# Half of the expert units move into the pass of their own routing, and every engine's order is laid out anew

**Trace summary.** The page is one execution under the profiler, slowest core; times in us unless marked ns, Lnnn a source line. Parts: engine busy times, 40 slices in busy tenths (PEclk is TensorE's granted clock), DMA queues, the critical chain, the costliest instruction groups (busy, mean ns, idle before and its releaser), DMA issues.

```text
span 798.3 us, 21098 instructions
## 1 busy us (share of the span) xinstructions
PE 691.5 (87%) x5954; PEld 570.9 (72%) x5954; DVE 674.6 (85%) x2519; ACT 599.1 (75%) x2610; POOL 210.9 (26%) x296
## 2 busy tenths in 40 slices
PE   0376788999989999999989899999989899989896
PEld 0355667787868777777868787777868787767665
DVE  7755798989898998989898998989898998977674
ACT  2563889788787969788787969788787979786552
POOL 7012031132323232132323232132323231231314
PEclk9865999999999999999999999999999999999799
DMA  6503343323342323223332323223332323221200
GB/s 182 173 2 107 98 116 95 86 76 108 93 108 79 106 63 83 86 72 105 92 106 79 106 70 83 85 67 105 92 106 79 106 77 90 59 81 28 67 1 27
DMA packets 79338, 68.68 MB, mean 86 GB/s; under 512 B 12985, under 2 KB 79297, under 8 KB 79297
## 3 DMA queue, kind: packets, MB, share of 16 engines
q1 hardware_dynamic: 79296, 68.20, 30.7%
HBM read 13.38 MB, written 4.19 MB: 22 GB/s over the span
## 4 chain that ended last, share of the span: by engine, by line
PE 68%; DVE 13%; ACT 9%; issue 6%; SPq 1%; DMA 1%; POOL 1%; POOLq 0%; ACTq 0%; DVEq 0%
PE bank L1423 23%; PE bank L1285 11%; PE bank L1297 10%; ACT space L589 7%; PE bank L1326 5%; PE bank L1370 4%; PE bank L1275 4%; PE bank L1386 3%; PE small L1344 3%; PE bank L1358 3%; PE bank L1404 2%; DVE r_key L951 2%; DVE x L1136 1%; DVE bank L882 1%; DVE space L891 1%
## 5 line engine op out<-in xcount | busy, mean ns | idle before, releaser
L589 ACT ACTIVATE space<-bank,nmax 128x128 f32<-128x128 f32 x1024 | 368.4, 431 | 17.6 <-DVE nmax L829 14.4
L589 ACT ACTIVATION_READ_ACCUMULATOR space<-bank,nmax 128x1 f32 x1024 | 268.8, 272 | 0.0
L1423 PE MATMUL bank<-w_experts,turned_h 128*128 128x512 f32 x768 | 208.8, 401 | 0.8
L1423 PEld LDWEIGHTS bank<-w_experts,turned_h 128*128 128x128 f32 x768 | 135.3, 189 | 25.5 <-issue 4.4
L882 DVE CUSTOM_DVE_ANT_0 bank<-bank,mask 128x128 f32<-128x128 f32 x512 | 132.7, 324 | 13.0 <-PE bank L1358 9.7
L515 POOL TENSOR_TENSOR space<-space 128x256 f32<-128x256 f32 x128 | 93.8, 733 | 73.8 <-ACT space L661 59.5
L1370 PE MATMUL bank<-ident,space 128*128 128x128 f32 x512 | 83.0, 286 | 31.6 <-ACT space L589 29.3
L1370 PEld LDWEIGHTS bank<-ident,space 128*128 128x128 f32 x512 | 56.6, 143 | 51.5 <-ACT space L589 48.5
L829 DVE TENSOR_REDUCE nmax<-bank 128x4 f32<-128x512 f32 x128 | 86.2, 674 | 4.6 <-PE bank L1326 4.6
L661 ACT ACTIVATE space<-bank,r_c 128x256 f32<-128x256 f32 x128 | 53.7, 473 | 39.4 <-PE bank L1423 35.5
L1326 PE MATMUL bank<-qs,ks 128*128 128x256 f32 x256 | 64.2, 340 | 16.9 <-DVE ks L1175 11.5
(11 more groups left out here) (116 smaller groups left out, 1262.1 us busy)
## 6 DMA issues: line engine op xcount, KB each, us to landing
qs<-q_split SPq DMA_DIRECT2D x192, 128.0 KB, 2.5
ks_in<-k_split SPq DMA_DIRECT2D x96, 128.0 KB, 2.5
ks<-k_split SPq DMA_DIRECT2D x96, 128.0 KB, 2.4
x_in<-in_x SPq DMA_DIRECT2D x16, 256.0 KB, 2.7
c_in<-in_ctx SPq DMA_DIRECT2D x16, 256.0 KB, 3.0
out<-space SPq DMA_DIRECT2D x16, 256.0 KB, 2.2
space<-in_L_ffn_expert_weights SPq DMA_DIRECT2D x3, 512.0 KB, 7.0
w_tok<-w_row SPq DMA_DIRECT2D x64, 4.0 KB
```

Of the source, the lines that this page charges most:

```text
L589: last = nc.scalar.activation(e[:, u % SLOTS, hh, b, :], scores[:, col:col + P], ACT.Exp, bias=nmax[:, u, hh * PAIR + b:hh * PAIR + b + 1] ...
L1423: last = nc.tensor.matmul(bank[:, bank_of(f"f{f}"), :], turned_h3[:, xp, c, b * TOK:(b + 1) * TOK], WE[:, wp, c, col:col + 2 * D], start=( ...
```

**Starting point.**

| | before |
|---|---|
| median of 3 runs | 801.38 us (800.98 to 802.0) |
| profiled execution: its time, its span | 800.09 us, 798.3 us |
| TensorE matmul busy (share of the span) | 691.5 us (87%) |
| VectorE busy | 674.6 us (85%) |
| ScalarE busy | 599.1 us (75%) |
| GpSimd busy | 210.9 us (26%) |
| expert matmuls (L1423), 768 of them, busy | 208.8 us |
| chain that ended last: PE, DVE, ACT | 68%, 13%, 9% |

**Task.**

```python
x = x + _attn(_layernorm(x), Wq, bq, Wk, bk, Wv, bv, Wo, bo)
x = x + _xattn(_layernorm(x), ctx, ctx, Wq2, bq2, Wk2, bk2, Wv2, bv2, Wo2, bo2)
x = x + _ffn(_layernorm(x), router_w, expert_weights)

def _ffn(h, router_w, expert_weights):
    probs = softmax(h @ router_w.T)
    topk_vals, topk_idx = top_k(probs, 2)
    topk_w = topk_vals / (topk_vals.sum(-1) + 1e-06)
    expert_out = einsum('nh,eho->eno', h, expert_weights)       # all 8 experts
    combined = expert_out[topk_idx]                             # the two picked
    return ((combined + probs[topk_idx]) * topk_w).sum(over the two)
```

**Change tried.** Units `f0` to `f3` get the stage ROUTE: they run in the pass in which their pair is routed, late in it, among the cross attention of the pair behind. Units `f4` to `f7` stay in EXPERTS, one pass later. The functions of the experts ask for the stage of their unit. The matmuls and sums are the same ones in the same number and on the same engines. The table of banks is a new one, and the lists of calls of all engines are put into a new order.

```diff
+EARLY_UNITS, EARLY_SUMS = 4, 2
 BANK_USERS = [
-    ("f0", EXPERTS, 4), ("f1", EXPERTS, 5), ("turn_ctx", CROSS, 6), ("s0", SELF, 3), ("f2", EXPERTS, 1),
...
+    ("turn_ctx", CROSS, 2), ("s0", SELF, 4), ("s1", SELF, 5), ("s2", SELF, 0), ("s3", SELF, 6),
+    ("turn_h2", CROSS, 3), ("k2", CROSS, 1), ("o2", ROUTE, 2), ("q2", CROSS, 3), ("s4", SELF, 4),
+    ("s5", SELF, 2), ("f4", EXPERTS, 5), ("f5", EXPERTS, 0), ("s6", SELF, 1), ("v2", CROSS, 5),
+    ("s7", SELF, 6), ("f6", EXPERTS, 3), ("f7", EXPERTS, 4), ("turn_h3", ROUTE, 0), ("turn_h1", PROJECT, 3),
...
+    ("c6", CROSS, 5), ("t3", CROSS, 2), ("c7", CROSS, 6), ("t4", CROSS, 3), ("f0", ROUTE, 2), ("o1", SELF, 0),
+    ("t5", CROSS, 4), ("t6", CROSS, 5), ("f1", ROUTE, 6), ("f2", ROUTE, 0), ("t7", CROSS, 4), ("f3", ROUTE, 3),
+    ("turn_r", CROSS, 6),
 ]
                 def scale_second(q):
-                    if not active(i, EXPERTS):
+                    stage = ROUTE if q < EARLY_SUMS else EXPERTS
+                    if not active(i, stage):
                         return
-                    act.wait_ge(expert_ready, FUNITS * ge + 2 * q + 2)
+                    g = i - stage
+                    act.wait_ge(expert_ready, FUNITS * g + 2 * q + 2)
...
                 def experts_half(h):
-                    if not active(i, EXPERTS):
+                    f = h // 2
+                    if not active(i, STAGE_OF[f"f{f}"]):
                         return
...
                     if first_half:
-                        if isinstance(i, int) and i == EXPERTS and f == 0:
+                        if f == 0:
+                            pe.wait_ge(emptied["turn_h3"], nth(i, "f0"))
+                        if isinstance(i, int) and i == STAGE_OF["f0"] and f == 0:
                             pe.wait_ge(w_low, 8 + 2 * C)
```

TensorE's list, first the head and then the tail of it, before (-) and after (+):

```diff
-                experts_half(0)
-                experts_half(1)
-                experts_half(2)
                 turn_ctx()
-                experts_half(3)
                 self_scores(0)
-                experts_half(4)
                 self_scores(1)
-                experts_half(5)
-                experts_half(6)
+                self_scores(2)
+                self_scores(3)
                 turn_h2()
-                self_scores(2)
                 project_k2(0)
                 project_k2(1)
                 project_out2(0)
                 project_out2(1)
...
                 cross_turn(4)
+                experts_half(0)
                 cross_attend(3)
                 project_out1(0)
+                experts_half(1)
                 cross_turn(5)
                 project_out1(1)
                 cross_turn(6)
+                experts_half(2)
+                experts_half(3)
+                experts_half(4)
                 cross_attend(4)
                 cross_attend(5)
+                experts_half(5)
                 cross_turn(7)
+                experts_half(6)
+                experts_half(7)
+                turn_r()
                 cross_attend(6)
-                turn_r()
                 cross_attend(7)
```

More of the change, by code:

```diff
@@ L35 @@
 STAGES = 5
+EARLY_UNITS, EARLY_SUMS = 4, 2
 BANK_USERS = [
-    ("f0", EXPERTS, 4), ("f1", EXPERTS, 5), ("turn_ctx", CROSS, 6), ("s0", SELF, 3), ("f2", EXPERTS, 1),
[L41 to L49, removed]
+    ("turn_ctx", CROSS, 2), ("s0", SELF, 4), ("s1", SELF, 5), ("s2", SELF, 0), ("s3", SELF, 6),
+    ("turn_h2", CROSS, 3), ("k2", CROSS, 1), ("o2", ROUTE, 2), ("q2", CROSS, 3), ("s4", SELF, 4),
+    ("s5", SELF, 2), ("f4", EXPERTS, 5), ("f5", EXPERTS, 0), ("s6", SELF, 1), ("v2", CROSS, 5),
+    ("s7", SELF, 6), ("f6", EXPERTS, 3), ("f7", EXPERTS, 4), ("turn_h3", ROUTE, 0), ("turn_h1", PROJECT, 3),
+    ("logits", ROUTE, 2), ("k1", PROJECT, 3), ("c0", CROSS, 1), ("c1", CROSS, 0), ("q1", PROJECT, 4),
+    ("c2", CROSS, 6), ("c3", CROSS, 5), ("v1", PROJECT, 2), ("t0", CROSS, 1), ("c4", CROSS, 3),
+    ("c5", CROSS, 4), ("t1", CROSS, 0), ("attended", CROSS, 1), ("t2", CROSS, 6), ("turn_o1", SELF, 0),
+    ("c6", CROSS, 5), ("t3", CROSS, 2), ("c7", CROSS, 6), ("t4", CROSS, 3), ("f0", ROUTE, 2), ("o1", SELF, 0),
+    ("t5", CROSS, 4), ("t6", CROSS, 5), ("f1", ROUTE, 6), ("f2", ROUTE, 0), ("t7", CROSS, 4), ("f3", ROUTE, 3),
+    ("turn_r", CROSS, 6),
 ]
@@ L429, in iteration @@
                 lay_q2()
+                spread_w()
                 store()
-                spread_w()
                 lay_k1()
@@ L540, in weigh_v @@
                             ALU.mult).then_inc(o1_ready, 1)
+                deviation1()
                 deviation3()
-                deviation1()
                 sum_second()
+                residual2()
                 weigh_v()
-                residual2()
+                residual1()
+                deviation2()
                 clear_operands()
-                residual1()
                 clear_v2()
-                deviation2()
             pipeline(pool, iteration)
@@ L652, in scale_second @@
                 def scale_second(q):
-                    if not active(i, EXPERTS):
+                    stage = ROUTE if q < EARLY_SUMS else EXPERTS
+                    if not active(i, stage):
                         return
-                    act.wait_ge(expert_ready, FUNITS * ge + 2 * q + 2)
+                    g = i - stage
+                    act.wait_ge(expert_ready, FUNITS * g + 2 * q + 2)
                     if q == 0:
-                        act.wait_ge(routed, ge + 1)
+                        act.wait_ge(routed, g + 1)
                     for e in (2 * q, 2 * q + 1):
-                        wait(act, second_summed, EX * ge + max(e - 3, 0))
+                        wait(act, second_summed, EX * g + max(e - 3, 0))
                         nc.scalar.activation(scaled[:, e % 4, :], bank[:, bank_of(f"f{2 * q + 1}"), (e % 2) * D:(e % 2 + 1) * D],
@@ L738, in iteration @@
                 high_ctx()
-                scale_second(0)
                 high_o2()
+                high_h2()
                 self_exps(0)
-                high_h2()
+                high_k2()
                 self_exps(1)
-                high_k2()
-                scale_second(1)
                 self_exps(2)
                 high_q2()
-                scale_second(2)
                 self_exps(3)
@@ L751, in iteration @@
                 self_exps(5)
+                scale_second(2)
                 high_h3()
+                scale_second(3)
                 high_h1()
-                scale_second(3)
                 self_exps(6)
@@ L769, in iteration @@
                 cross_exps(5)
-                copy_turned(4)
                 cross_exps(6)
                 cross_exps(7)
+                copy_turned(4)
+                base()
+                spread_r()
                 copy_turned(6)
-                spread_r()
+                scale_second(0)
+                scale_second(1)
                 copy_r()
-                base()
             pipeline(act, iteration)
@@ L894, in sum_first @@
                 def sum_first(q):
-                    if not active(i, EXPERTS):
+                    stage = ROUTE if q < EARLY_SUMS else EXPERTS
+                    if not active(i, stage):
                         return
-                    dve.wait_ge(expert_ready, FUNITS * ge + 2 * q + 1)
+                    g = i - stage
+                    dve.wait_ge(expert_ready, FUNITS * g + 2 * q + 1)
                     for e in (2 * q, 2 * q + 1):
                         if e == 0:
-                            dve.wait_ge(base_ready, ge + 1)
+                            dve.wait_ge(base_ready, g + 1)
                         else:
-                            dve.wait_ge(first_summed, EX * ge + e)
+                            dve.wait_ge(first_summed, EX * g + e)
                         nc.vector.scalar_tensor_tensor(
@@ L1176, in lay_k1 @@
                                               ks1_in[:].rearrange("r g (e t) -> r e g t", t=8)).then_inc(k1_laid, 1)
-                sum_first(0)
+                low_ctx()
                 self_max(0)
-                low_ctx()
+                low_o2()
+                low_h2()
                 self_max(1)
-                low_o2()
                 statistics1()
-                low_h2()
-                sum_first(1)
                 self_max(2)
@@ L1191, in iteration @@
                 statistics_x2()
+                self_max(3)
+                self_invert(1)
                 aggregate_x2()
+                self_max(4)
+                self_invert(2)
+                low_k2()
                 sum_first(2)
-                low_k2()
-                self_invert(1)
-                self_max(3)
                 low_q2()
-                self_invert(2)
-                self_max(4)
+                self_max(5)
                 normalize3()
-                self_max(5)
+                normalize1()
+                self_max(6)
+                self_invert(3)
                 sum_first(3)
-                normalize1()
-                split_first()
```

(78 more changed lines are left out.)

**Outcome.** The edit saved 3.2% of the run time.

The kernel after the change takes 775.94 us (median of 4 runs, 773.13 to 776.25) against 801.55 us before: a ratio of 0.9681, 95% interval 0.9667 to 0.9695.

A forecast was written before the change was run, and what follows sets the result against it. The prediction took TensorE to bound the full passes, busy 187 of 200 us. From 801.4 us it took 3 and 4 at the end, added 1 for the fill and took 2 for the full passes: 793 us, range 781 to 804.

The forecast's parts named there:

- the end: Last pass and the pass of the last cross attention: 3 us and 4 us less.
- the fill: First routing pass: gets 5.7 us more work, mostly into idle time, so 1 us more.
- twelve full passes: Full passes between fill and drain: 0.2 us gained a pass, 2 us in all.
- the cap: Full passes: filling TensorE's waits of 3.6 us in 100 could give at most 1.5 us a pass.
- the wait for ScalarE's exponentials: Cross attention in full passes: where visible, TensorE's idle time is this wait, 3.6 us in 100.
- The feared tail: End of each full pass: routing, early sums and last copies in one VectorE row become the limit, 1 us more a pass.
- The forecast's way to a slower kernel: Full passes: banks wait for routing, 12 us lost against 6 gained, 807 us; chance of slower by over 0.2%: 0.24.
- the feared wait: Full passes: banks of f0 to f3 and of the last turn wait for the routing, 1 us more a pass.
- The last row of expert matmuls: Drain: the last pass halves, but four banks wait for the last pair's routing, so 3 of 5.7 us gained.
- The pass of the last cross attention: Near the end: 5.7 us of full work ahead of TensorE's waits (2.41 and 1.41 us) goes, 4 us less.

**Why the prediction was wrong.**

The forecast was 793 us, with a range of 781 to 804 us, as a sum of 3 and 4 us gained at the end, 1 us lost in the fill and 2 us gained in twelve full passes; 775.9 us were measured. It had the direction and where the moved work would land; all its terms were mis-sized and one was missing.

- **The full passes are the main cause, and were put nearly nine times too small.** I counted 0.2 us a pass: at most 1.5 us from the waits that the trace names, of which I let a row of VectorE's steps at the pass's end take 1.3 us. Measured: 1.73 us a pass, more than the cap, 20.8 of the 24.1 us by which the span shrank. A full pass has two parts with different limits. In the first, up to the first cross scores, TensorE was busy 24.96 of 24.96 us. The second took 19.80 us with TensorE busy 17.00. The change took 24 expert matmuls, 5.7 us in a row, out of the first part, which fell by 5.69 us to 19.27, and put them into the second, which grew by only 3.97 us to 23.77. Of the gain, 1.01 us a pass is standing still that is gone (2.80 to 1.79 us); the other 0.71 us is TensorE's busy time, shorter for the same matmuls, and no run explains it.

- **Why the second part took them in for less than they take: it was set by a chain across engines, not by the load of VectorE or ScalarE.** In the kernel before, cutting VectorE's busy time there from 18.50 to 13.47 us left it at 19.81 us; cutting both VectorE (to 13.26) and ScalarE (18.01 to 12.10) left it at 19.03 us. And in the new kernel, with the same four units taken from between the cross attention and put in one row behind it, in the same pass, the second part took 22.0 us without them, the row 6.2 us more, and the kernel 842.1 us in place of 775.9. So in between they cost 1.8 us by this run, whose clock was lower there (0.95), and 4.0 us against the kernel before; behind, all of their time.

- **My reading of the waits was too narrow.** I put the spare time down to the wait for ScalarE's exponentials, as the releasers of TensorE's idle time name them. With these exponentials cut, the old kernel's pass fell by 0.6 us only and other waits took their place (796.3 us); the new kernel's pass did not move (774.3 us). The last releaser of a wait is one link; it does not tell what the stretch costs without it.

- **The feared tail did not become the limit.** The forecast's way to a slower kernel was that routing, early sums and last copies in one row at the pass's end would hold back the banks; the same row was to eat 1.3 us a pass of the gain. In full passes TensorE goes from the last attention matmuls to the next pass's context turn with no wait, and expert matmuls run there beside that row on VectorE. With the move made in the old lists, the feared wait is there, 1.88 us a pass for a bank, and the kernel takes 875.1 us; the larger share of that loss is TensorE's busy time, 45.06 us a pass in place of 41.96 at a granted clock of 0.93. So the move does not pay in the old order with those banks. With the units put back at the head in the new order it took 920.3 us, at a clock of 0.91, with two new waits of 2.32 and 1.81 us that my own dealing of the banks brought in, so that this run does not price the order by itself.

- **The start was missing from the sum.** In the old kernel GpSimd cleared operands for 11.5 us while VectorE's first normalization took 12.68 us; in the new one a reorder of GpSimd's list puts the clearing later, and the normalization takes 0.73 us. Two exchanged lines of that list alone, in the old kernel, gave 797.0 us against 802.6 (ratio 0.9941, 0.9907 to 0.9975), and the third pass began 4.5 us earlier, which is most of the 5.8 us by which the start shrank. I looked at the diff of TensorE's list and passed over GpSimd's.

- **The end was mis-sized: 7 us forecast, 0.8 us gained.** The last row of expert matmuls was to be halved, for 3 us. It still holds 48: the early units of the last pair need that pair's own normalized input, which comes at the end of a chain of projection, normalization and turn, and nothing is left to run beside it. TensorE waits there 2.52, 1.47 and 1.00 us; the granted clock of the routing pass is 0.83 and of the last row 0.82, a mix of the levels 1.2 and 2.4 GHz, where both were 1.00 before, and the 48 matmuls take 13.64 us in place of 11.45. The Trainium skill, "TensorE: Matmul & The Clock Gate", section "Part 1: The HAM clock gate", calls the low clock the default that activity lifts; by that rule the trace agrees, since the fall comes with those waits. The pass of the last cross attention was to give 4 us, because 5.7 us of full work ahead of its first wait go. They did go: from the head of that pass to its first turn of the exponentials it took 25.80 us before and 20.26 after. But the four units of the pair that is routed in it come in behind that wait, and the rest of its cross attention took 17.34 us in place of 13.60; the sum had left that out, and the pass gave 1.8 us.

- **The fill was mis-sized too:** 1 us lost was forecast, 3.2 us was measured in the third and fourth pass. The fourth, the first that routes, went from 38.04 to 41.57 us, so that only 2.2 of its 5.7 us of new work fell into idle time, not most of it.

One figure runs through these terms: wherever four units went in among the cross attention, they made it 3.5 to 4.0 us longer for 5.7 us of matmuls (3.97 in a full pass, 3.74 in the last cross attention, 3.53 in the first routing pass; the new order has its part in each). The full passes gain because the first part gives back the whole 5.7 us.

Open is which share of the 1.73 us a pass the new order has by itself. One piece can be seen in the traces: before, a routing step of VectorE in the chain of the second part took 1.13 us while GpSimd added a residual; after, the same step takes 0.18 us. But in the new order an earlier routing step takes 0.78 us beside another GpSimd instruction, where it took 0.17 us before, and it lies on the new chain. What the two come to together was not isolated by a run.

**What to carry to other kernels.**

In a pipelined kernel with fixed lists on each engine, split a pass into stretches and ask for each one which engine is full; where one stretch is full of TensorE and the next is a chain across engines, moving independent matmuls from the first into the second pays, though the pass as a whole looks bound by TensorE: the first gives back their whole time (5.7 us here), the second takes them in for part of it (4.0 us). A sum for such a move needs both: what goes, and what comes in elsewhere, in the first and last passes too. Whether a stretch is bound by load or by a chain is told by cutting the load and looking at its length, not by the last releaser of the waits. Such a move goes with its order: the same matmuls behind the stretch, or in it with banks dealt out badly, made the kernel 40 to 73 us slower than before, part of it by a lower granted clock (0.93 to 0.96 in the passes read).

**What the runs showed of the hardware.**

A VectorE instruction can stand through several GpSimd instructions in a row: the first normalization, 0.73 to 0.74 us for two instructions when alone, took 12.68 us. Its first instruction took 11.41 us, while GpSimd cleared operands from 5.96 to 17.3 us, and its second 1.34 us beside the residual addition behind them. The Trainium skill, "SBUF — State Buffer", section "Who interferes with whom", says that the two share a pair of ports under an exclusive lock and that issue order decides who blocks; the trace agrees, GpSimd's row having begun at 5.96 and the normalization at 6.04 us, and shows besides that the wait lasted through the whole row of clearings, not one of them. The same shows in small in the kernel before: a routing step of VectorE with 16 elements a partition beside GpSimd's residual addition (start, length).

```profile
368.61 1.13 DVE L951 TENSOR_TENSOR r_key<-r_eq,falling 128x16 f32<-128x16 f32 x1
...
368.44 1.27 POOL L472 TENSOR_TENSOR x_o<-x_in,brow 128x512 f32<-128x512 f32 x1 [6.41 <-DVE stats L810]
```

In the kernel after, where no GpSimd instruction runs at that time, and below it the step that now meets one:

```profile
350.17 0.18 DVE L956 TENSOR_TENSOR r_key<-r_eq,falling 128x16 f32<-128x16 f32 x1
344.44 0.78 DVE L968 TENSOR_TENSOR r_hot<-falling,r_first 128x16 f32<-128x16 f32 x1
344.13 1.06 POOL L537 TENSOR_TENSOR o<-v,w_tok 128x512 f32<-128x512 f32 x1 [8.20 <-DMA w_tok<-w_row]
```

A lower clock of TensorE went with many short waits in the full passes: with the early units in a row behind the cross attention, TensorE stood still 4.3 of the 22.0 us of the second part, in waits of 0.3 to 1.2 us, and the granted clock was 0.95 there and 0.91 in the row of matmuls that follows. It was 1.00 in both parts of the kernel after (1.8 us of the second part's 23.8 standing still) and of the kernel before (2.8 of 19.8).
